# Second attention: how the exponentials of one head of each pair are transposed

**Profile.** How to read it: one execution, slowest core, us unless ns; L and a number is a source line. 1 busy time by engine, 2 the same in 40 slices (tenths; PEclk the granted TensorE clock), 3 DMA queues, 4 the chain that set the end, 5 groups by cost and what they waited for, 6 DMA issues and landing times. The chain is left out here.

```text
span 1702.8 us, 23829 instructions
## 1 busy us (share of the span) xinstructions
PE 1436.5 (84%) x7735; PEld 713.1 (42%) x7735; DVE 885.5 (52%) x2700; ACT 936.8 (55%) x1844; POOL 269.1 (16%) x277
## 2 busy tenths in 40 slices
PE   2488889886638099999999999999999999999374
PEld 1123333321226034454454554544554554554253
DVE  2445555562311056657667657567567567566211
ACT  0277777775413066656656656656566566566031
POOL 4100222222224300000100100100101002001235
PEclk9999999999869589999999999999999999999787
DMA  3345555458047300000100000000000000000062
GB/s 70 81 95 128 117 116 115 100 104 146 7 141 240 65 14 19 20 14 26 33 14 26 32 26 20 31 20 20 21 23 17 20 26 20 14 26 20 13 149 25
DMA packets 83145, 94.11 MB, mean 55 GB/s; under 512 B 19934, under 2 KB 60845, under 8 KB 83024
## 3 DMA queue, kind: packets, MB, share of 16 engines
q1 hardware_dynamic: 72016, 86.21, 20.1%
q0 software_dynamic: 11008, 6.39, 2.6%
HBM read 61.75 MB, written 36.09 MB: 57 GB/s over the span
## 5 line engine op out<-in xcount | busy, mean ns | idle before, releaser
L1458 DVE CUSTOM_DVE_ANT_0 biased<-s_ps,bias 128x512 f32<-128x512 f32 x512 | 332.4, 687 | 63.2 <-PE s_ps L1268 43.8
L1387 ACT ACTIVATE probs_b<-biased,low 128x512 f32<-128x512 f32 x512 | 362.6, 711 | 3.2 <-DVE low L1458 3.2
L643 ACT ACTIVATE probs_a<-score_ps,gbound 128x1024 f32<-128x1024 f32 x256 | 268.3, 1113 | 133.0 <-PE score_ps L872 132.9
L1379 ACT ACTIVATE pT<-p_ps 128x512 f32<-128x512 f32 x256 | 152.1, 594 | 300.0 <-PE p_ps L1279 298.7
L1279 PEld LDWEIGHTS p_ps<-ident,probs_b 128*128 128x128 f32 x2048 | 227.6, 141 | 167.5 <-issue 121.9
L1279 PE MATMUL p_ps<-ident,probs_b 128*128 128x128 f32 x2048 | 277.8, 277 | 5.0 <-ACT pT L1379 3.8
L1268 PE MATMUL s_ps<-kT,qT 64*128 64x512 f32 x1024 | 258.0, 621 | 1.4 <-ACT kT L1373 1.4
L1293 PE MATMUL o_psb<-pT,v_b 128*64 128x512 f32 x1024 | 233.8, 598 | 0.0
L1466 DVE COPY pT<-p_ps 128x512 f32<-128x512 f32 x256 | 176.3, 689 | 61.5 <-PE p_ps L1279 61.4
L872 PE MATMUL score_ps<-q_stack,k_stack 128*128 128x512 bf16 x512 | 144.3, 392 | 32.8 <-DMA q_stack<-q_parts 21.7
L351 POOL DMA_INDIRECT slots<-rows_r,slot_r x128 | 125.9, 983 | 222.3 <-issue 123.2
(11 more groups left out here) (148 smaller groups left out, 1336.9 us busy)
## 6 DMA issues: line engine op xcount, KB each, us to landing
inv_row<-inv_rows SPq DMA_DIRECT2D x128, 128.0 KB, 2.8
k_stack<-k_parts SPq DMA_DIRECT2D x96, 96.0 KB
q_stack<-q_parts SPq DMA_DIRECT2D x96, 96.0 KB
bias_skew<-bias_rows SPq DMA_DIRECT2D x8, 1024.0 KB, 12.4
w_f<-in_w SPq DMA_DIRECT2D x32, 256.0 KB, 5.6
bias<-bias_skew SPq DMA_DIRECT2D x16, 448.0 KB, 11.7
q_parts<-parts SPq DMA_DIRECT2D x40, 128.0 KB, 2.4
inv_rows<-inv_turned SPq DMA_DIRECT2D x256, 1.0 KB
```

The lines of the kernel that those rows point to most:

```text
L643: nc.scalar.activation(probs[q % 2][:, c % 4, :], score_ps[c % 2][:, :], ACT.Exp, bias=gbound[:, :]).then_inc(p_ready.sem, 1)
L1379: nc.scalar.activation(pT[t % TB][0][:, :], p_ps[0][:, :], ACT.Copy).then_inc(pT_ready[0].sem, 1)
L1387: nc.scalar.activation(probs[n % 2][:, s, i, :], biased[k % 2][s][:, :], ACT.Exp, bias=low[n % 2][:, s, i:i + 1], scale=-1.0, accum_out=su ...
L1458: nc.vector.tensor_tensor_reduce(out=biased[k % 2][s][:, :], in0=s_ps[k % 2][s][:, :], in1=bias[:, h, off:off + S], scale=1.0, scalar=3.0e ...
```

**Timings so far.**

| what | value |
|---|---|
| time, median of 3 runs (lowest to highest) | 1703.82 us (1699.52 to 1705.5) |
| the profiled execution's own time | 1704.53 us |
| its span in the profile | 1702.8 us |
| PE (TensorE matmul) busy | 1436.5 us, 84% |
| DVE busy | 885.5 us, 52% |
| ACT busy | 936.8 us, 55% |
| POOL busy | 269.1 us, 16% |
| first and last transpose of exponentials start | 616.0 and 1576.2 us |

**Computes.**

```python
def _L0_attn_b_ref(hidden_states, Wq, Wk, Wv, Wo, rel_bias_table):
    ...
    q = (hidden_states @ Wq).reshape(B, S, H, dh)
    k = (hidden_states @ Wk).reshape(B, S, H, dh)
    v = (hidden_states @ Wv).reshape(B, S, H, dh)
    position_bias = compute_position_bias(rel_bias_table, S, S)
    scale = 1.0 / math.sqrt(dh)
    scores = jnp.einsum('bqhd,bkhd->bhqk', q, k) * scale + position_bias
    probs = jax.nn.softmax(scores, axis=-1)
    ctx = jnp.einsum('bhqk,bkhd->bqhd', probs, v).reshape(B, S, H * dh)
    attn_output = ctx @ Wo
    return attn_output
...
x = x + _L0_attn_a_ref(_layernorm(x, axis=-1), L0_attn_a_Wq, L0_attn_a_Wk, L0_attn_a_Wv, L0_attn_a_g_scale)
x = x + _L0_ffn_ref(_layernorm(x, axis=-1), L0_ffn_w_router, L0_ffn_w1, L0_ffn_b1, L0_ffn_w2, L0_ffn_b2)
x = x + _L0_attn_b_ref(_layernorm(x, axis=-1), L0_attn_b_Wq, L0_attn_b_Wk, L0_attn_b_Wv, L0_attn_b_Wo, L0_attn_b_rel_bias_table)
x = x + _L0_ffn_ref(_layernorm(x, axis=-1), L0_ffn_w_router, L0_ffn_w1, L0_ffn_b1, L0_ffn_w2, L0_ffn_b2)
```

**Modification.** Head 0 of a pair is transposed by TensorE as before, but tile by tile of queries and one step earlier, and ACT alone copies it. Head 1 is no longer transposed by TensorE: DVE transposes each 128x512 tile within its 32x32 blocks (`nc.vector.transpose` into `blocks`), and 16 DMAs per pair on the SyncE queue move the strips of 32 partitions to their places in `crossed`, each 32 partitions x 4 runs of 512 B. The product with v reads both from access patterns and comes one step later than before in the schedule. The exponentials are taken in place in a ring of four tiles. x is no longer held whole in SBUF in this stage but in a ring of three batches, loaded from DRAM. The output product and the routing have a PSUM bank of their own (`r_ps`), and `p_ps` is one bank in place of two. The SyncE queue issues a pair's 16 DMAs between the store and the reading back of its inverse sums.

```diff
+        HELD, RING, BLK = 3, 4, 32
+        NB = S // BLK
...
-        biased = [[sb(f"biased{m}{s}", [P, S]) for s in two] for m in two]
+        tile = [[sb(f"tile{m}{s}", [P, S]) for s in two] for m in range(RING)]
...
-        probs = [sb(f"probs_b{n}", [P, 2, TB, S]) for n in two]
...
-        pT = [[sb(f"pT{m}{s}", [P, S]) for s in two] for m in range(TB)]
+        pT = [sb(f"pT{n}", [P, TB, S]) for n in two]
+        blocks = [sb(f"blocks{n}", [P, NB, TB, BLK]) for n in two]
+        crossed = [sb(f"crossed{n}", [P, TB, P // BLK, TB, BLK]) for n in two]
...
-        p_ps = [ps(f"p_ps{s}", S) for s in two]
+        p_ps = ps("p_ps", S)
+        r_ps = ps("r_ps", S)
...
-        LEAD, FIRST, LAST = -2, 3, 19
+        LEAD, FIRST, LAST = -2, 4, 20
...
+            def cross(b, n):
+
+                wait(sp, blocked, b, TB * (n + 1))
+                since(sp, av_done, b, n - 1)
+                sp.sem_inc(g["passed_sp"], 1)
+                src = blocks[n % 2][:, :, :, :].rearrange("p (c m) i j -> p c m (i j)", m=P // BLK)
+                dst = crossed[n % 2][:, :, :, :, :].rearrange("p c a i j -> p c a (i j)")
+                for a in range(P // BLK):
+                    for m in range(P // BLK):
+                        sp.dma_start(dst[m * BLK:(m + 1) * BLK, :, a, :],
+                                     src[a * BLK:(a + 1) * BLK, :, m, :]).then_inc(crossed_in[n % 2], 16)
...
                     sp.dma_start(row.rearrange("s t (k j) -> (s t) k j", k=4)[:, k, :],
                                  inv_turned[n % 2][32 * k:32 * k + 2 * TB, :]).then_inc(inv_out.sem, 16)
+                cross(b, n)
                 wait(sp, inv_out, b, 64 * (n + 1))
...
-            def turn(b, t):
-                n, kt = t // TB, t % TB
-                if kt == 0:
-                    wait(pe, p_ready, b, 8 * n + 8)
-                for s in two:
-                    since(pe, pT_ready[s], b, t)
-                    for i in range(TB):
-                        last = nc.tensor.transpose(p_ps[s][:, i * P:(i + 1) * P],
-                                                   probs[n % 2][:, s, i, kt * P:(kt + 1) * P], g["ident"][:, :])
-                    last.then_inc(pT_ps.sem, 1)
...
+            def turn(b, k):
+                wait(pe, p_ready, b, 2 * k + 1)
+                since(pe, pT_ready, b, k)
+                for kt in range(TB):
+                    last = nc.tensor.transpose(p_ps[:, kt * P:(kt + 1) * P],
+                                               tile[k % RING][0][:, kt * P:(kt + 1) * P], g["ident"][:, :])
+                last.then_inc(pT_ps.sem, 1)
+
+            def values(b, n):
+                since(pe, ctx_ready, b, n)
+                if n % TB == 0:
+                    wait(pe, v_ready, b, n + TB)
+                wait(pe, pT_ready, b, TB * (n + 1))
+                pe.wait_ge(crossed_in[n % 2], crossings(b, n))
+                for kt in range(TB):
+                    moved = (pT[n % 2][:, kt, :].rearrange("p (i a j) -> p i a j", i=TB, j=BLK),
+                             crossed[n % 2][:, kt, :, :, :].rearrange("p a i j -> p i a j"))
+                    for s in two:
+                        h = 2 * n + s
+                        last = nc.tensor.matmul(o_ps[own(s), :], v[:, kt, h * DH:(h + 1) * DH], moved[s],
+                                                start=(kt == 0), stop=(kt == TB - 1), skip_group_check=True)
                 last.then_inc(av_done.sem, 1)
...
                 for e, d in at:
-                    if d % 2 == 1 and 0 <= d - 3 < ND:
-                        for kt in range(TB):
-                            values(e, 2 * (d - 3) + kt)
...
+                    if d % 2 == 0 and 0 <= d - 4 < ND:
+                        values(e, d // 2 - 2)
...
-                nc.scalar.activation(probs[n % 2][:, s, i, :], biased[k % 2][s][:, :], ACT.Exp,
+                nc.scalar.activation(tile[k % RING][s][:, :], tile[k % RING][s][:, :], ACT.Exp,
...
-                since(dve, p_ready, b, 2 * k - 3 + s)
+                since(dve, (pT_ps, blocked)[s], b, k - RING + 1)
...
-            def copy_pT(b, t):
-                since(dve, av_done, b, t - 3)
-                wait(dve, pT_ps, b, 2 * t + 2)
-                nc.vector.tensor_copy(pT[t % TB][1][:, :], p_ps[1][:, :]).then_inc(pT_ready[1].sem, 1)
+            def block(b, k):
+
+                n, i = k // TB, k % TB
+                if i == 0 and b * PAIRS + n >= 2:
+                    dve.wait_ge(crossed_in[n % 2], crossings(b, n) - CROSS)
+                wait(dve, p_ready, b, 2 * k + 2)
+                nc.vector.transpose(blocks[n % 2][:, :, i, :], tile[k % RING][1][:, :]).then_inc(blocked.sem, 1)
```

More of the change, by code:

```diff
@@ L104, in norm_buffers @@
                 var=sb(f"ln_vareps_{tag}", [P, TB]), rstd=sb(f"ln_r_{tag}", [P, TB]))
-def norm_vector(nc, dve, g, sig, buf, b, out_of, free_out):
-    x_res = g["x_res"]
-    for i in range(TB):
[L111 to L122, removed]
 def norm_pool(nc, pool, g, sig, buf, b):
@@ L145, with __init__ @@
     SLOTS = BEFORE + 10
-    def __init__(self, nc, g, sb, sem, f):
-        self.nc, self.g, self.f = nc, g, f
+    def __init__(self, nc, g, sb, sem, f, x, held):
+        self.nc, self.g, self.f, self.x, self.held = nc, g, f, x, held
         def own(name, shape, dt=F32):
@@ L178, in __init__, with x_tile @@
         self.rows_free = Signal(sem(f"r_rows_free{f}"), 1)
+    def x_tile(self, b, i):
+        return self.x[:, (b % self.held) * TB + i, :]
     def per_tile(self, t):
@@ L202, in norm_stats @@
         for i in range(TB):
-            self.nc.vector.bn_stats(self.stats[:, i, :], self.g["x_res"][:, b * TB + i, :]).then_inc(self.step.sem, 1)
+            self.nc.vector.bn_stats(self.stats[:, i, :], self.x_tile(b, i)).then_inc(self.step.sem, 1)
     def norm_moments(self, dve, b):
@@ L217, in norm_rows @@
         for i in range(TB):
-            self.nc.vector.tensor_scalar(self.rows[:, 0, i, 0:D], self.g["x_res"][:, b * TB + i, :],
+            self.nc.vector.tensor_scalar(self.rows[:, 0, i, 0:D], self.x_tile(b, i),
                                          self.moments[:, i, 0:1], self.rstd[:, i:i + 1],
@@ L433, in attention_a @@
         x_res = g["x_res"]
-        r = Router(nc, g, sb, sem, 0)
+        r = Router(nc, g, sb, sem, 0, x_res, B)
         stats, moments = sb("ln_stats_a", [P, NT, 6]), sb("ln_moments_a", [P, NT, 2])
@@ L1081, in attention_b @@
         two = range(2)
+        HELD, RING, BLK = 3, 4, 32
+        NB = S // BLK
         ln = NormSignals(sem, "b")
         lnb = norm_buffers(sb, "b")
-        x_res = g["x_res"]
+        x_ring = sb("x_ring", [P, HELD * TB, D])
         xn = sb("xn_b", [P, TB, D])
@@ L1105, in attention_b @@
         NS = PAIRS * TB
-        x_in = [sem(f"x_in{n}") for n in range(2)]
+        x_in = [sem(f"x_in{n}") for n in range(HELD)]
         x_out = sem("x_out")
-        r = Router(nc, g, sb, sem, 1)
+        r = Router(nc, g, sb, sem, 1, x_ring, HELD)
         xT_ps, xT_ready = Signal(sem("xT_ps_b"), 1), Signal(sem("xT_ready_b"), 1)
@@ L1114, in attention_b @@
         p_ready = Signal(sem("p_ready_b"), 2 * NS)
-        pT_ps = Signal(sem("pT_ps"), 2 * NS)
-        pT_ready = [Signal(sem(f"pT_ready{s}"), NS) for s in two]
-        av_done = Signal(sem("av_done_b"), NS)
+        pT_ps, pT_ready = Signal(sem("pT_ps"), NS), Signal(sem("pT_ready"), NS)
+        blocked = Signal(sem("blocked"), NS)
+        crossed_in = [sem(f"crossed_in{n}") for n in two]
+        CROSS = 16 * TB * (P // BLK)
+        av_done = Signal(sem("av_done_b"), PAIRS)
         pad_clear = sem("pad_clear")
@@ L1120, in attention_b @@
         inv_out = Signal(sem("inv_out"), 64 * PAIRS, primed=False)
-        inv_in = Signal(sem("inv_in"), 32 * PAIRS, primed=False)
+        inv_in = [sem(f"inv_in{n}") for n in two]
         ctx_ready = Signal(sem("ctx_ready"), PAIRS)
@@ L1126, in attention_b @@
         ND = NS // 2
-        LEAD, FIRST, LAST = -2, 3, 19
+        LEAD, FIRST, LAST = -2, 4, 20
         X_AT = (-2, 0)
         V_AT = {(-2, 1): 0, (0, 0): 1, (0, 1): 2, (2, 0): 3, (4, 0): 4, (6, 0): 5, (8, 0): 6, (10, 0): 7}
-        Y_AT = (2 + ND, 1)
+        Y_AT = (3 + ND, 1)
         def pair_of(d):
@@ L1139, in laps @@
             return [(b, s)] + ([(b + 1, s - ND)] if more else [])
-        turned, logits, counts = m_ps[:, :], m_ps[:, 0:TB * E_N], m_ps[:, TB * E_N:2 * TB * E_N]
+        turned, logits, counts = r_ps[:, :], r_ps[:, 0:TB * E_N], r_ps[:, TB * E_N:2 * TB * E_N]
         def tiles(t):
             return t.rearrange("p (t e) -> p t e", e=E_N)
-        ROUTE = dict(stats=19, rows=21, turn=(22, 1), copy=22, logits=(24, 1), shift=24,
-                     exps=25, pick=25, runs=27, counts=(28, 1), take=28, address=29)
-        R_STEPS = range(19, 30)
+        ROUTE = dict(stats=20, rows=22, turn=(23, 1), copy=23, logits=(24, 1), shift=24,
+                     exps=25, pick=26, runs=28, counts=(29, 1), take=29, address=30)
+        R_STEPS = range(20, 31)
```

(99 more changed lines are left out.)

13 lines of the change are left out of this document (3 added, 10 removed).

**Effect.** About level: a run takes 0.46% more time than it did.

| | before | after |
|---|---|---|
| time, median of 10 runs each (lowest to highest) | 1703.64 us (1699.52 to 1705.5) | 1710.67 us (1707.73 to 1716.39) |
| ratio after to before, 95% interval | | 1.0046 [1.0033, 1.0059] |
| span of the profiled execution | 1702.8 us | 1707.5 us |
| PE busy | 1436.5 us | 1350.1 us |
| DVE busy | 885.5 us | 879.7 us |

The kernel became 0.5% slower, although TensorE is busy for 86 us less. These are the rows of the page after that answer to the earlier trace rows: the DMA queue, ACT's copy of the transposed blocks, the matmuls of the transposes; and with them the block transpose on DVE.

The account below looks back on a forecast made before the run. TensorE was taken to bound the kernel, busy 249.18 of 250 us. 1704 - 139 (transposes removed) + 32 (waits given back) + 8 (filling and draining) = 1605 us, plus 10 for the crossing: 1615 us, between 1580 and 1705 us 8 times in 10.

Parts of the forecast that it names:

- What is removed: On TensorE, half of the transposes go: 277.8/2 = 139 us, 2.2 us of a pair.
- DVE has room: On DVE, 86 us free of 250: a block transpose in place of a PSUM copy should fit.
- What is given back on TensorE: Second turn of a step waits for ACT's copy of the first: 0.2 to 0.3 us a step, 25 to 40 us.
- The crossing: Head 1's 16 DMAs a pair on SyncE's queue: 9 to 11 us mostly hides; 10 us set aside in the likeliest case.
- The issues: On SyncE, a DMA every 0.41 us: 16 take 6.6 us, queue taken 9 us of a pair of about 12.3 us.
- The packets: 2048 packets of 512 B, 128 for each DMA engine, at 76 ns each: at most 9.7 us.
- The slack of the crossing: From last block transpose to product with v: about 10 us, roughly the pair's period less 1.8 us.
- the rival of the prediction: Crossings take 13 us, period 14.8 us, TensorE idles: about 1762 us; slower by over 0.3% had chance 0.14.
- The ends: Filling and draining cost some 8 us more, since the last pair's crossing is exposed.

**Why the prediction was wrong.**

It forecast 1615 us (1580 to 1705), 89 us faster; the kernel became 7 us slower. A batch is here a sixth of the time between the starts of the first and the seventh output product: 122.9 us before, 121.3 us after. Point by point:

**The main cause.** The time that TensorE was relieved of came back as time in which TensorE waits. What it waits for are ACT's copies out of PSUM, which the removed transposes and the old place of the product with v had covered: these waits rose from 5.5 to 83.8 us over the stage. Over six batches TensorE's busy time fell by 69.6 us and its idle time rose by 59.6 us. Close behind lies a second limit, SyncE's queue of DMA issues, which is taken for 13.3 to 13.7 us by a pair of heads that took 13.9 us before. With only 4 of a pair's 16 DMAs issued the kernel took 1693.6 us, and its batches 121.0 us against 121.3, so the queue did not hold up the changed kernel's steady part. With ACT's copies alone cut from 0.60 to 0.20 us the kernel took 1685.1 us and a batch 117.6 us, and TensorE then waited for the DMAs (51.4 us in 34 places, 15.1 us in 7 before the cut). With both it took 1619.2 us and a batch 111.0 us. That this lies near the forecast of 1615 us is a coincidence: this kernel leaves out 12 of the 16 strips of head 1 and most of ACT's copying, which the change did not, and the forecast's terms were off in both directions.

**What is removed: 139 us, oversized.** The term was half of the busy time of the transposes' group, 136 ns each. In a stream one costs less: before, eight of them start at 1059.00 and the next matmul at 1059.93 us, 0.116 us each. So 1024 of them are worth 119 us (14.9 us a batch). The rest of the group's busy time is the end of its last matmul, which overlaps with the one that follows. A group of four that is followed by a wait pays that end in full, and so 1024 transposes still have 164.7 us of busy time where half of the old figure is 138.9. The Trainium skill, in "TensorE: Matmul & The Clock Gate", section "Step-by-step: what each phase is for", says that back to back the drain of one matmul is hidden under the fill of the next, and that one that stands alone cannot hide it. The trace agrees: single transposes last 0.28 us and start 0.116 us apart.

**DVE has room: right.** The block transpose takes 706 ns where the copy took 689, and DVE's busy time did not grow.

**What is given back on TensorE: 25 to 40 us. This is the step that failed.** It counted one wait, that of the second turn of transposes of a step for ACT's copy of the first out of the single PSUM bank, and that one was 13.0 us (3.8 before), less than forecast. It did not ask what else the removed transposes and the old place of the product with v were covering, and all waits for ACT's copies together grew by 78.3 us. The k projection waits for the copy of q (25.9 us; eight transposes had covered it, four do not), and the scores wait for the copy of k (37.7 us; the product with v had stood between them, and was moved one step). With the projections moved so that the product with v stands before the scores again, the second fell to 4.8 us and those for the copies of q and of the transposed blocks rose from 38.9 to 50.8 us; the kernel took 1690.9 us. The removed work alone would give a batch of 122.9 - 14.9 = 108.0 us; shorter copies came to 117.6 us, and to 111.0 us with the queue free too.

**The crossing (the 16 DMAs of a pair): mis-sized in both halves, in opposite directions.** The issues were priced at 0.41 us from the loads of the first attention, and took 0.66 us, so that the queue is taken for nearly the whole of a pair and not for three quarters. The two loads of the inverse sums in the same rows, 1.09 us together or 0.55 us each, would have been nearer. The packets were priced at 76 ns. The queue's DMA engine time grew by 5643 us (40.7% of 16 x 1707.5 us less 20.1% of 16 x 1702.8 us), which is 43 ns for each of the 131,072 packets of 512 B (64 pairs of 2048), or 5.5 us of a pair per engine and not 9.7. With 16 DMAs of a quarter of the bytes the 16 issues still take 10.05 us and the kernel 1708.6 us. In this kernel the number of issues counted, and the bytes hardly; with short copies, where the queue is the limit, fewer bytes were not run. The forecast set 10 us aside for the crossing: TensorE's waits for it are 15.1 us, 1.7 us of them in the six batches.

**The slack of the crossing: wrong, and too small.** The prediction had about 10 us between the last block transpose of a pair and its product with v. In the trace the transpose ends at 1054.01 and the product begins at 1068.40 us, 14.4 us later, at a period of about 14 us. This is why the crossing, issue and landing together some 13 us, is hidden in the steady part, and why the rival of the prediction (a crossing of 13 us, hence a period of 14.8 us and 1762 us) did not come true although the crossing did take 13 us. A landing takes 2.1 us after its issue, and 1.8 us with a quarter of the bytes. The Trainium skill, "DMA: Bandwidth & Descriptors", section "Anatomy of one DMA — SWDGE (gpsimd) path", puts about 2 us on the fixed part of a DMA, for GpSimd's path; the 1.8 us measured at 16 KB on SyncE's queue, another path, come near it.

**The ends: 8 us forecast, 13.3 us measured** (8.1 up to the first output product, 5.2 from the seventh to the eighth). Two steady batches would have gained 3.2 us in their place, so the ends cost some 16.5 us. The last pair has nothing to cover its crossing:

```profile
1578.10 1.08 PE L1306 MATMUL o_psb<-pT,v_b 128*64 128x512 f32 x1 [8.06 <-DMA crossed<-blocks]
```

TensorE stands still for 8.06 us and then runs at half speed: its granted clock is 0.50 from 1578 to 1582 us, the lower of its two levels (1.2 GHz), and this product with v takes 5.6 us where others take 3.7. The pair before it does the same after shorter waits. With 4 of 16 crossings the last stretch takes 105.8 us instead of 116.3.

What stays open: how much of the short-copy runs' gain comes from ACT being less busy (its in-order exponentials delay a copy by up to 0.5 us), and how much from the copy's own length. The kernel before was not run with short copies; its waits for ACT's copies were 5.5 us in all.

**What to carry to other kernels.**

Work that is removed from the engine that bounds a kernel is worth only what the next wait allows. Before you count it, list for each matmul that follows the removed work which copy it needs, and whether what is left between them is longer than that copy and whatever the copying engine has to finish first (here four transposes, 0.6 us, against 0.6 us of copy, 0.1 us for both hand-overs and 0.5 us of an exponential). Count a queue of DMA issues like an engine: number of DMAs times the price of one, against the period, and take the price from a DMA as like as possible, since issues here cost 0.32 to 0.66 us. When two limits lie close together, relieve them one at a time and together; each alone can look harmless.

**What the runs showed of the hardware.**

- One DMA from SBUF to SBUF, 32 partitions x 4 runs of 512 B, cost SyncE's queue about 0.66 us (16 in 10.3 to 11.3 us). With one run per partition it cost 0.64 us (16 in 10.05 us). The DRAM to SBUF loads of 96 KB cost 0.41 us (from start to start), those of 128 KB that spread the inverse sums 0.55 us (2 in 1.09 us), and small stores of 1 KB 0.32 us (4 in 1.28 us). A quarter of the bytes and packets took 3% off this price; what sets it stays open.
- 512 B packets between SBUF partitions took 43 ns of a DMA engine each.
- DVE transposes a 128x512 float32 tile in 32x32 blocks in 0.706 us, a copy of that shape out of PSUM took 0.689 us.
- TensorE reads its moving operand in runs of 32 floats (128 B) at no cost that the trace shows: 0.59 us for a matmul of 128x512 on `crossed` as on `pT`.
- After standing still for 8.06 us TensorE worked at a granted clock of 0.50 for about 4 us, with 1.06 to 1.12 us for a matmul that otherwise takes 0.59 us.
